# Message-passing layer: messages and sums in another order of 32-column blocks

### Which function is being tuned?

```python
hid = silu(edge_scalars @ fc_w1 / 8)
w1, w2, w3, w4, w5 = split(hid @ fc_w2 / 8)          # 64, 64, 32, 32, 32 columns
es, ev = h_s[src], h_v[src]                          # 64 scalars, 32 vectors
e0, e1 = edge_attr[:, :1], edge_attr[:, 1:4]
m_s1 = w1 * es * e0
m_s2 = w4 * einsum('eci,ei->ec', ev, e1) / sqrt(3)
m_v1 = (w2 * es)[:, :, None] * e1[:, None, :]
m_v2 = w3[:, :, None] * ev * e0[:, :, None]
m_v3 = w5[:, :, None] * cross(ev, e1[:, None, :]) / sqrt(2)
agg_s = segment_sum(concat([m_s1, m_s2]), dst) / 4
agg_v = segment_sum(concat([m_v1, m_v2, m_v3]), dst) / 4
o_s, o_v = agg_s @ lin2_ws * a, einsum('nci,cd->ndi', agg_v, lin2_wv) * a
```

### What was edited?

The columns of a message tile are put in another order, counted in units of 32 columns. Each product of the sums now moves five units, 160 columns; before, three moved 160 and one, for the y component, 192, with a block of C in it that nothing used. The two products of the upper partitions write every second unit of the sums, even units for e0 and odd ones for y. The two of the lower partitions write units 0 to 4 (z) and 5 to 9 (x). The sums are 320 columns wide instead of 352, without the gap of 32 columns that was cleared at the start. ScalarE's copy of the sums takes even units first and then odd ones, and the turn reads pieces at columns 0, 192 and 96. VectorE still makes six multiplications a step; A and B are two instructions now and the three blocks of D are one. The rows of the second layer's weights move to fit.

```diff
-M_C, M_A, M_FY, M_FZ, M_DX, M_DY, M_B, M_DZ, M_FX, MSG = 0, 96, 160, 192, 224, 256, 288, 352, 384, 416
+U_C, U_A, U_FY, U_DX, U_FZ, U_B, U_DY, U_FX, U_DZ, UNITS = 0, 3, 5, 7, 8, 9, 10, 12, 13, 14
+MSG = NV * UNITS
...
-SUM_X, SUM_GAP, SUM_Z, SUM_0, SUM_Y, SUMS = 0, 160, 192, 0, 160, 352
-TURNED_AT = (0, 224, 96)
+SUMS = 10 * NV
+TURNED_AT = (0, 6 * NV, 3 * NV)
-B_ROW = (32, 32, 64)
-CROSS = ((0, 0, 2, -1), (0, 96, 1, 1), (1, 96, 0, -1), (1, 0, 2, 1), (2, 0, 1, -1), (2, 32, 0, 1))
+B_SLOT = (2, 1, 0)
+CROSS = ((0, 0, 1, -1), (0, 96, 2, -1), (2, 0, 0, 1), (2, 96, 1, 1), (1, 0, 2, 1), (1, 96, 0, -1))
...
-                act.activation(b["sums"][:, half, :], b["sum_ps"][half][:, 0:SUMS], ACT.Copy)\
+                act.activation(b["sums"][:, half, :].rearrange("p (t k c) -> p t k c", t=2, c=NV),
+                               b["sum_ps"][half][:, 0:SUMS].rearrange("p (k t c) -> p t k c", t=2, c=NV), ACT.Copy)\
                    .then_inc(b["sum_ok"], 1)
...
-                m = b["msg"][:, n % 2, :, :]
+                m = b["msg"][:, n % 2, :, :].rearrange("p t (u c) -> p t u c", c=NV)
...
-                dve.tensor_tensor(
-                    blocks(m, M_A, 2, M_B - M_A, NS), blocks(w, W_AB, 2, NS, NS),
-                    g[:, :, 0:NS].unsqueeze(2).broadcast_to([P, STEP_TILES, 2, NS]), ALU.mult)
-                for at, of, first, count in ((M_C, W_C, 0, 3), (M_DX, W_D, 0, 2), (M_FY, W_F, 1, 2),
-                                             (M_DZ, W_D, 2, 1), (M_FX, W_F, 0, 1)):
-                    last = dve.tensor_tensor(
-                        blocks(m, at, count, NV, NV),
-                        w[:, :, of:of + NV].unsqueeze(2).broadcast_to([P, STEP_TILES, count, NV]),
-                        blocks(g, NS + NV * first, count, NV, NV), ALU.mult)
-                last.then_inc(b["msg_ok"], 1)
+                w1, w2 = (w[:, :, at:at + NS].rearrange("p t (k c) -> p t k c", c=NV) for at in (W_AB, W_AB + NS))
+                es = g[:, :, 0:NS].rearrange("p t (k c) -> p t k c", c=NV)
+                ev = g[:, :, NS:FEAT].rearrange("p t (k c) -> p t k c", c=NV)
+
+                def vectors(units, of, comps):
+                    count = len(range(UNITS)[units])
+                    return dve.tensor_tensor(
+                        m[:, :, units, :], w[:, :, of:of + NV].unsqueeze(2).broadcast_to([P, STEP_TILES, count, NV]),
+                        ev[:, :, comps, :], ALU.mult)
+
+                dve.tensor_tensor(m[:, :, U_A:U_A + 2, :], w1, es, ALU.mult)
+                dve.tensor_tensor(m[:, :, U_B:U_B + 3:2, :], w2, es, ALU.mult)
+                vectors(slice(U_C, U_C + 3), W_C, slice(0, 3))
+                vectors(slice(U_DX, UNITS, 3), W_D, slice(0, 3))
+                vectors(slice(U_FY, U_FZ + 1, 3), W_F, slice(1, 3))
+                vectors(slice(U_FX, U_FX + 1), W_F, slice(0, 1)).then_inc(b["msg_ok"], 1)
...
-            for ps in b["sum_ps"]:
-                dve.memset(ps[0:64, SUM_GAP:SUM_Z], 0.0)
...
-                run = M_B - M_FY
-                y_runs = m[:, M_FY:M_FY + 2 * run].rearrange("p (k c) -> p k c", k=2)[:, :, 0:3 * NV]
-                lo, hi = ps[0:64, :], ps[64:128, :]
+                lo = ps[0:64, 0:SUMS].rearrange("p (u c) -> p u c", c=NV)
+                hi = ps[64:128, 0:SUMS].rearrange("p (u c) -> p u c", c=NV)
                 for out, lhs, rhs, start, stop in (
-                    (hi[:, SUM_0:SUM_0 + 5 * NV], s0, m[:, M_C:M_C + 5 * NV], first, end),
-                    (lo[:, SUM_Z:SUM_Z + 5 * NV], sz, m[:, M_FZ:M_FZ + 5 * NV], first, end),
-                    (hi[:, SUM_Y:SUM_Y + 6 * NV].rearrange("p (k c) -> p k c", k=2), sy, y_runs, False, end),
-                    (lo[:, SUM_X:SUM_X + 5 * NV], sx, m[:, M_DY:M_DY + 5 * NV], False, end),
+                    (hi[:, 0:10:2, :], s0, m[:, U_C:U_C + 5, :], first, end),
+                    (lo[:, 0:5, :], sz, m[:, U_DX:U_DX + 5, :], first, end),
+                    (hi[:, 1:10:2, :], sy, m[:, U_FY:U_FY + 9:2, :], False, end),
+                    (lo[:, 5:10, :], sx, m[:, U_B:U_B + 5, :], False, end),
                 ):
```

More of the change, by code:

```diff
@@ L149, in _ @@
                 (k["scs"][0:P:2, 0, :], sc_ws), (k["scs"][1:P:2, 1, :], sc_ws),
-                (ws[32:64, 0, :], lin2_ws[64:96, :]), (ws[96:128, 0, :], lin2_ws[64:96, :]),
+                (ws[32:64, 0, :], lin2_ws[64:96, :]), (ws[64:96, 0, :], lin2_ws[64:96, :]),
                 (ws[0:96, 1, :], lin2_ws[0:96, :]),
@@ L155, in _ @@
                 to += [(k["l1v"][d, d], lin1_wv), (k["scv"][d, d], sc_wv)]
-                at = B_ROW[c]
-                to += [(wv[at:at + 64, c, d], lin2_wv[0:64, :]),
+                to += [(wv[32:96, B_SLOT[c], d], lin2_wv[0:64, :]),
                        (wv[NV * c:NV * c + NV, 3, d], lin2_wv[64:96, :])]
@@ L807, in sum_tile @@
                 ps = b["sum_ps"][t // TILES_W]
-                m = b["msg"][:, n % 2, t, :]
+                m = b["msg"][:, n % 2, t, :].rearrange("p (u c) -> p u c", c=NV)
                 s0, sx, sy, sz = (b["s"][:, n % 2, t, c, :] for c in range(4))
-                run = M_B - M_FY
-                y_runs = m[:, M_FY:M_FY + 2 * run].rearrange("p (k c) -> p k c", k=2)[:, :, 0:3 * NV]
-                lo, hi = ps[0:64, :], ps[64:128, :]
+                lo = ps[0:64, 0:SUMS].rearrange("p (u c) -> p u c", c=NV)
+                hi = ps[64:128, 0:SUMS].rearrange("p (u c) -> p u c", c=NV)
                 for out, lhs, rhs, start, stop in (
-                    (hi[:, SUM_0:SUM_0 + 5 * NV], s0, m[:, M_C:M_C + 5 * NV], first, end),
-                    (lo[:, SUM_Z:SUM_Z + 5 * NV], sz, m[:, M_FZ:M_FZ + 5 * NV], first, end),
-                    (hi[:, SUM_Y:SUM_Y + 6 * NV].rearrange("p (k c) -> p k c", k=2), sy, y_runs, False, end),
-                    (lo[:, SUM_X:SUM_X + 5 * NV], sx, m[:, M_DY:M_DY + 5 * NV], False, end),
+                    (hi[:, 0:10:2, :], s0, m[:, U_C:U_C + 5, :], first, end),
+                    (lo[:, 0:5, :], sz, m[:, U_DX:U_DX + 5, :], first, end),
+                    (hi[:, 1:10:2, :], sy, m[:, U_FY:U_FY + 9:2, :], False, end),
+                    (lo[:, 5:10, :], sx, m[:, U_B:U_B + 5, :], False, end),
                 ):
```

### What does the profiler show before the change?

How to read it: one execution, slowest core, us unless ns; L and a number is a source line. 1 busy time by engine, 2 the same in 40 slices (tenths; PEclk the granted TensorE clock), 3 DMA queues, 4 the chain that set the end, 5 groups by cost and what they waited for, 6 DMA issues and landing times. The chain is left out here.

```text
span 2310.4 us, 63895 instructions
## 1 busy us (share of the span) xinstructions
PE 2244.1 (97%) x21698; PEld 1930.0 (84%) x21698; DVE 1812.1 (78%) x3942; ACT 1495.0 (65%) x4190; POOL 1614.6 (70%) x1622
## 2 busy tenths in 40 slices
PE   5979999999999999999999999999999999999997
PEld 4758888888888888888888888888888888888885
DVE  6757788887888887888877888877888877888867
ACT  3856666666666666666666666666666666666655
POOL 0157777777777777777777777777777777777726
PEclk9989999999999999999999999999999999999995
DMA  4533333333333333333333333333333333333319
GB/s 121 169 88 94 88 88 89 88 89 92 89 88 86 86 87 89 86 86 86 86 89 88 86 86 86 87 90 86 87 86 87 87 90 86 87 86 87 87 37 280
DMA packets 156091, 217.30 MB, mean 94 GB/s; under 512 B 32640, under 2 KB 128832, under 8 KB 156048
## 3 DMA queue, kind: packets, MB, share of 16 engines
q0 software_dynamic: 77392, 136.17, 23.7%
q1 hardware_dynamic: 78368, 79.81, 12.7%
q10 hardware_dynamic: 288, 0.85, 0.1%
HBM read 200.65 MB, written 16.06 MB: 94 GB/s over the span
## 5 line engine op out<-in xcount | busy, mean ns | idle before, releaser
L576 POOL DMA_INDIRECT gathered<-h_table,src_sb x1563 | 1556.7, 996 | 528.7 <-issue 417.2
L650 ACT ACTIVATE weighted_onehot<-onehot,edge_stream 128x64 f32<-128x64 f32 x2088 | 527.3, 335 | 280.0 <-DVE onehot L677 280.0
L717 DVE TENSOR_TENSOR messages<-weights_ps,gathered 128x384 f32<-128x384 f32 (+2 forms) x1305 | 574.9, 506 | 0.0
L819 PE MATMUL sums_ps_b<-messages,weighted_onehot 128*64 128x160 f32 (+1 forms) x6264 | 549.9, 308 | 0.0
L819 PE MATMUL sums_ps_a<-messages,weighted_onehot 128*64 128x160 f32 (+1 forms) x6264 | 523.4, 310 | 0.0
L819 PEld LDWEIGHTS sums_ps_b<-messages,weighted_onehot 128*64 128x64 f32 x6264 | 476.0, 136 | 17.6
L735 DVE TENSOR_TENSOR acc<-acc,out_ps 96x128 f32 x524 | 147.0, 281 | 404.1 <-PE out_ps L857 403.7
L819 PEld LDWEIGHTS sums_ps_a<-messages,weighted_onehot 128*64 128x64 f32 x6264 | 432.5, 137 | 29.7 <-issue 0.2
L800 PE MATMUL weights_ps<-fc,hidden_parts 128*128 128x224 f32 x3132 | 414.5, 282 | 3.4 <-DVE messages L717 3.4
L800 PEld LDWEIGHTS weights_ps<-fc,hidden_parts 128*128 128x128 f32 x3132 | 372.9, 193 | 4.2 <-issue 4.2
L837 PEld LDWEIGHTS turned_ps<-ident,sums 128*128 128x128 f32 x1566 | 161.9, 141 | 237.7 <-ACT sums L630 165.1
(11 more groups left out here) (95 smaller groups left out, 1364.4 us busy)
## 6 DMA issues: line engine op xcount, KB each, us to landing
edge_stream<-in_edge_stream SPq DMA_DIRECT2D x261, 204.0 KB
gathered<-h_table,src_sb POOLq DMA_INDIRECT x1563
xin<-in_x SPq DMA_DIRECT2D x24, 320.0 KB, 3.5
h_table<-rows POOLq DMA_DIRECT2D x24, 320.0 KB, 4.4
x_again<-in_x SPq DMA_DIRECT2D x24, 320.0 KB, 4.6
y<-out_rows SPq DMA_DIRECT2D x24, 320.0 KB, 3.9
dst_i<-in_dst SPq DMA_DIRECT2D x1, 783.0 KB, 6.4
src_sb<-in_src ACTq DMA_DIRECT2D x1, 783.0 KB, 6.6
```

The lines of the kernel that those rows point to most:

```text
L576: pool.indirect_dma_start(b["rows"][:, slot, t, :], None, table[:, :], bass.IndirectOffsetOnAxis(ap=of, axis=0)).then_inc(b["rows_in"][slo ...
L650: last = act.activation(b["s"][:, n % 2, t, c, :], b["hot"][:, t, :], ACT.Copy, scale=b["est"][:, n % RING, at:at + 1])
L717: last = dve.tensor_tensor(blocks(m, at, count, NV, NV), w[:, :, of:of + NV].unsqueeze(2).broadcast_to([P, STEP_TILES, count, NV]), blocks ...
L819: last = pe.matmul(out, lhs, rhs, start=start, stop=stop, skip_group_check=True)
```

### How long did it take before?

| | |
|---|---|
| median of 3 runs | 2315.76 us (2312.35 to 2316.09) |
| profiled execution, own time | 2312.56 us |
| its span | 2310.4 us |
| granted TensorE clock, mean over the span | 0.985 |
| TensorE busy, matmul | 2244.1 us (97%) |
| VectorE busy | 1812.1 us (78%) |
| ScalarE busy | 1495.0 us (65%) |
| GpSimd busy | 1614.6 us (70%) |
| first and last product of the sums begin | 153.3 and 2248.1 us |
| VectorE's wait for the second linear layer (200 to 2200 us) | 376.4 us in 248 waits |

### What was expected?

TensorE was taken to set the edge pass's pace, its longer half giving 80 us and ScalarE's copy 6, with GpSimd capping the gain at about 69. It took 60 us as likeliest, leaving 2256 us, range 2234 to 2286.

### What happened to the run time?

Change in run time: -3.5%.

| | before | after |
|---|---|---|
| median time | 2315.64 us | 2233.59 us (2231.25 to 2234.88) |
| ratio to before, 95% interval | | 0.9646 (0.9634 to 0.9658) |
| span of the profiled execution | 2310.4 us | 2231.8 us |
| first and last product of the sums begin | 153.3, 2248.1 us | 155.3, 2169.4 us |
| a step, mean of the 261 (last start less first start, by 261) | 8.03 us | 7.72 us |

The change took 82 us, 3.5%. Nearly all of it lies between the first and the last product of the sums: 2094.8 us before, 2014.1 us after, 80.7 us less, or 0.155 us for each of the 522 windows. What lies behind the last product took the same (62.3 and 62.4 us).

A forecast was written before the change was run, and what follows sets the result against it.

The forecast's parts named there:

- The main cause: TensorE's sums in the edge pass: the longer half sets the pace, 9.1% goes, 0.15 us a window, 80 us in all.
- the total: TensorE's sums, the alternative: the total of columns counts, 4.8% goes, 0.08 us a window, 42 us; no chance given.
- The ground that the prediction gave for the overlap: Sums products: records take 302 or 326 ns, but 24 start within 1.69 us, so the two halves' products must overlap.
- the cap: GpSimd's gathers: 1563 of 996 ns with 0.30 us between need 2026 of 2095 us, so about 69 us can go.
- ScalarE's copy: Window b's sums copy, on the path to the second turn: 352 to 320 columns saves some 0.024 us a step, 6 us.
- The rest: VectorE's multiplications: as many columns in as many instructions as before.
- the way to a slower kernel: Blocks of 32 columns slow products or sorting copy: 0.2 us more a step, 2368 us; chance of slower 0.08.

### Why the prediction of 2256 us missed the measured 2233.59 us

**The main cause was forecast.** The prediction held that products for the two halves of the output partitions overlap, so that the longer half, 352 of the 672 columns of a tile, sets the time of a window (the sums of three tiles), and priced the change to 320 and 320 at 80 us. The whole gain is that: the stretch from the first to the last product of the sums shrank by 80.7 us. With the y product alone put back to 192 columns the kernel took 2314.14 us, as before the change (0.9997 of it); with the z product of the other half widened by as much, 2317.66 us. By the starts of ScalarE's two copies that wait for the windows, a window takes 1.71 us where the longer half has 352 columns, whichever half that is, 1.55 where it has 320, and 1.39 where both have 288: 1.62, 1.61 and 1.61 ns for a column of the longer half. By the total, 672, 640 and 576 columns, it would be 0.85, 0.81 and 0.80. With 32 columns taken from the lower half alone, 608 in all, the window still took 1.55 us. The kernel took 2232.91 us there, no gain over the 2233.59; but the window is the evidence, since GpSimd's limit, told of below, would have hidden all but some 5 us of a gain in the kernel's time.

The ground that the prediction gave for the overlap was weaker than its result. It compared records of 302 ns with 24 starts within 1.69 us; but 24 such records are 7.2 us, over four times the 1.69, and two halves side by side account for a factor of two. The lengths of records did not show it; the runs above do.

The Trainium skill has this use of the array: by TensorEngine Tiling (Array Packing), section Overview, the array can work as several independent smaller ones, and by its section When to Use Tiling a left-hand free dimension of 64 allows two of them by columns. The trace agrees: 1.61 to 1.62 ns a column for the longer half, whatever the other half moved up to that.

**The step that failed is the cap.** The prediction let GpSimd limit the gain to 69 us, since 1563 gathers of 0.996 us with 0.30 us between them need 2026 us, and compared that with the 2095 us of TensorE's sums; from this it took 60 us as the likeliest, 9 us under its own cap without a reason, and under the 80 that TensorE gave. The limit is real, but the cap was too small. With 32 columns taken from either half, which left out one block of the x and one of the y component, GpSimd ran with nothing but its 0.30 us gaps, VectorE waited 198 us for gathered rows, and the kernel took 2228.96 us in one run: 87 us below the time before. The change uses 82 of these, and VectorE has no wait for gathered rows in the changed kernel's edge pass, so the cap cost it nothing. That the two are so near is chance: GpSimd's gaps are down to 0.30 us in the changed kernel too, and its gathers take 2015.6 us from first to last, the sums 2014.1.

Where the 69 was wrong, from the spans of before and of that run (2310.4 and 2226.8 us, 83.6 us apart):
- GpSimd works ahead of TensorE, with rows for up to four steps in its ring of buffers. Its last gather began at 2214.0 us before, 34.1 us ahead of the last product of the sums (2248.1); where it binds it is 12.4 us ahead, and the stretch from the last gather to the end shrinks from 96.4 to 74.3 us, by 22 us. The prediction left this lead out.
- A gather's mean is not fixed. It fell from 0.996 to 0.987 us, 14 us over all 1563. The prediction kept it at 0.996.
- The gaps between gathers fell by 48 us in sum (523.8 to 476.0). The prediction's 69 stood for this term alone, and was too large for it: it took the 2095 us of TensorE's sums, but from the first gather to the last it is 2079 us before.

**ScalarE's copy gave nothing.** After a window's sums are copied to SBUF, TensorE turns (transposes) them and ScalarE copies the turned piece. The prediction put the copy of window b's sums, 0.46 us, on the path to the second turn, and 6 us on its narrower form. The copy did shrink, to 0.44 us, but the wait ahead of the second turn stayed at 0.63 us in the mean (0.69 in the steps at 1106 us before and 1103 us after). In these two steps the copy of the first turn begins 0.67 us behind that turn's weight load before and 0.66 after: it waits for the turn, not for the sums' copy, which ends 0.08 us earlier before the change and 0.11 after it. In three steps of four it begins some 0.59 us behind the load both before (1114.31 to 1114.89) and after (1110.67 to 1111.26). There the longer copy of before ended just as it began (1114.89), and the shorter one of after ended 0.03 us earlier (1111.23) without moving it. The trace puts the wait down to the copy of the sums, but the second turn begins 0.11 us behind the end of the copy of the first turned piece, before and after.

**The rest held.** VectorE's six multiplications take 3.07 us a step before and 3.08 after, and the way to a slower kernel, strides of 32 columns, cost nothing: with the strided layout kept and only the y product's 192 columns put back the time was that of before.

### What carries over to other kernels?

Where products go to separate halves of the output partitions, as here, add up the columns of each half: the longer sum was the price of a window, and columns trimmed from the shorter half bought nothing. Before discounting a gain because another engine seems near its limit, compare that engine's work with its own stretch, from its first instruction to its last, and add the lead that its ring of buffers gives it. Read the length of an overlapped stretch of matmuls from the instructions that wait for it, and not from the distance of its first records, which here went with the shorter half.

### What did the runs show of the hardware?

The two halves of the output partitions ran side by side, each through its own products. The first record of window b began 1.69 us after that of window a before and 1.68 after, with 320 columns in the shorter half both times, and 1.52 us with 288 columns in it, whether the longer half had 320 or 288. The copies that wait for the windows went with the longer half: 1.71, 1.55 and 1.39 us apart for 352, 320 and 288 columns.

A gather on GpSimd has a median of 0.949 us in the changed kernel, and about one in each step, which runs while VectorE makes the weighted one-hot, takes more: in the step shown 1.24 us, ending 0.22 us behind VectorE's two instructions.

```profile
1107.12 1.29 DVE L692 TENSOR_TENSOR weighted_onehot<-onehot,edge_stream 128x512 f32<-128x512 f32 x2
...
1107.39 1.24 POOL L578 DMA_INDIRECT gathered<-h_table,src_sb  x1 [0.30 <-issue]
```

What lengthens it was not isolated; the extra time stayed when VectorE waited for rows, in the run with 32 columns less in either half (mean 0.987 us against 0.986).
